# A six-layer decoder on eight cores: token-major second quantisation, wider score maxima, new issue orders

**Profile.** The page is one execution under the profiler, slowest core; times in us unless marked ns, Lnnn a source line. Parts: engine busy times, 40 slices in busy tenths (PEclk is TensorE's granted clock), DMA queues, the critical chain, the costliest instruction groups (busy, mean ns, idle before and its releaser), DMA issues.

```text
span 451.9 us, 8619 instructions; the slowest of 8 cores (445.8 to 451.9 us)
## 1 busy us (share of the span) xinstructions
PE 349.4 (77%) x3270; PEld 269.6 (60%) x3270; DVE 346.7 (77%) x784; ACT 253.9 (56%) x433; POOL 170.9 (38%) x293
## 2 busy tenths in 40 slices
PE   0889878476758887998899899999979787754126
PEld 0767646254446666676678688887867666532114
DVE  1257989969998756758698884869457796999997
ACT  2453413134227575666656555565844977989653
POOL 2664401785988572100332313314223241243320
PEclk9999989578855999999999999999998898985558
DMA  7994000102243426000163313222432300000002
GB/s 197 265 252 132 1 1 0 49 1 73 71 121 95 146 78 210 4 2 1 43 180 97 101 36 107 71 73 71 131 89 57 90 3 3 1 24 1 1 0 71
DMA packets 34530, 33.35 MB, mean 74 GB/s; under 512 B 6920, under 2 KB 32488, under 8 KB 34488
## 3 DMA queue, kind: packets, MB, share of 16 engines
q1 hardware_dynamic: 33816, 31.73, 25.1%
q10 hardware_dynamic: 672, 1.07, 0.9%
HBM read 12.40 MB, written 1.05 MB: 30 GB/s over the span
## 4 chain that ended last, share of the span: by engine, by line
DVE 37%; PE 32%; ACT 9%; POOL 9%; issue 7%; DMA 3%; SPq 2%; DVEq 0%; POOLq 0%; ACTq 0%
PE banks L1363 4%; DVE chain_m L773 4%; PE banks L1526 3%; PE banks L1400 3%; DVE chain_arena L866 3%; ACT chain_xn L1133 3%; DMA chain_mask_c<-in_mask_cols 3%; PE banks L1392 2%; PE banks L1484 2%; DVE chain_stat L761 2%; POOL chain_rs L1739 2%; DVE chain_arena L1071 2%; PE banks L1354 2%; PE banks L1380 2%; ACT chain_arena L1182 2%
## 5 line engine op out<-in xcount | busy, mean ns | idle before, releaser
L773 DVE TENSOR_REDUCE chain_m<-banks 128x4 f32<-128x512 f32 x64 | 41.8, 684 | 19.6 <-PE banks L1392 19.5
L1133 ACT ACTIVATE chain_xn<-chain_xa,chain_nm,chain_rs 128x256 f32<-128x256 f32 x48 | 27.8, 635 | 31.4 <-POOL chain_nm L1741 31.3
L1756 POOL TENSOR_TENSOR chain_arena<-chain_arena 128x512 bf16<-128x512 f32 x24 | 29.3, 1226 | 33.9 <-ACT chain_arena L1166 33.9
L1392 PE MATMUL banks<-chain_arena 96*128 96x128 bf16 (+1 forms) x384 | 31.5, 231 | 9.5 <-issue 7.3
L1182 ACT ACTIVATE chain_arena<-banks 128x1024 f32<-128x1024 f32 x32 | 32.5, 1022 | 6.5 <-PE banks L1447 6.4
L1392 PEld LDWEIGHTS banks<-chain_arena 96*128 96x128 bf16 (+1 forms) x384 | 25.5, 104 | 15.2 <-issue 10.9
L1810 POOL TENSOR_TENSOR chain_arena<-chain_arena 128x512 f32<-128x512 f32 x16 | 22.3, 1403 | 27.3 <-DVE chain_arena L910 27.2
L1736 POOL TENSOR_SCALAR chain_ng<-chain_sv 128x2 f32<-128x2 f32 x24 | 6.3, 264 | 65.8 <-DVE chain_sv L764 65.7
L1765 POOL CAST chain_m<-chain_m 128x16 bf16<-128x16 f32 x24 | 6.4, 268 | 64.2 <-DVE chain_m L773 64.1
L1400 PE MATMUL banks<-chain_arena,chain_va 128*32 128x128 f32 x768 | 27.8, 290 | 2.0 <-ACT chain_arena L1182 1.8
L1841 POOL TENSOR_TENSOR chain_arena<-chain_arena 128x256 f32<-128x256 f32 x16 | 16.5, 1031 | 33.0 <-DVE chain_arena L1071 33.0
(11 more groups left out here) (307 smaller groups left out, 1027.0 us busy)
## 6 DMA issues: line engine op xcount, KB each, us to landing
chain_arena<-chain_arena SPq DMA_DIRECT2D x144, 128.0 KB, 2.4
chain_xn<-in_ctx SPq DMA_DIRECT2D x4, 256.0 KB, 7.2
chain_xa<-in_x SPq DMA_DIRECT2D x4, 256.0 KB, 7.9
late<-in_w1t SPq DMA_DIRECT2D x1, 1024.0 KB, 14.8
f_w2t<-in_w2t SPq DMA_DIRECT2D x1, 1024.0 KB, 17.6
out<-chain_xa SPq DMA_DIRECT2D x4, 256.0 KB, 2.2
wqkv0T<-in_wqkv0T ACTq DMA_DIRECT2D x1, 768.0 KB, 7.1
wihT<-in_whh SPq DMA_DIRECT2D x1, 768.0 KB, 7.9
```

The source lines that it names most:

```text
L773: e.tensor_reduce(m, s.rearrange("p (j o) t -> p j o t", o=2), AX.X, ALU.max, negate=True).then_inc(*c.dve.now(f"{tag}_mx{u}"))
L1133: e.activation(out, source, ACT.Identity, scale=t["rs"][:, b:b + 1], bias=t["nm"][:, b:b + 1]).then_inc(*done(f"{tag}_xn{b}"))
L1392: mm = e.matmul(c.ps[:, i, c0:c0 + T], t["Sq"][0:rows, h, j, b, :], t["Sk"][0:rows, h, j, b, :], start=True, stop=True)
L1756: e.tensor_tensor(flat(t["P" + name][:, 2]), flat(t["r" + name]), flat(t["P" + name][:, 1]), ALU.subtract).then_inc(*c.pool.now(f"{tag}_{n ...
```

**Starting point.**

- median of 3 runs: 452.38 us (451.85 to 456.36)
- span of the profiled core, the slowest; all cores: 451.9 us; 445.8 to 451.9 us
- TensorE (PE) busy: 349.4 us, 77%
- VectorE (DVE) busy: 346.7 us, 77%
- ScalarE (ACT) busy: 253.9 us, 56%
- GpSimd (POOL) busy: 170.9 us, 38%
- chain that ended last: DVE 37%, PE 32%, ACT 9%, POOL 9%, issue 7%

**Reference program.**

```python
def act_quant(x):
    scale = 127.0 / jnp.clip(jnp.max(jnp.abs(x), axis=-1, keepdims=True), 1e-05)
    return jnp.clip(jnp.round(x * scale), -128, 127) / scale
def weight_quant(w):
    scale = 1.0 / jnp.clip(jnp.mean(jnp.abs(w)), 1e-05)
    return jnp.clip(jnp.round(w * scale), -1, 1) / scale
h = act_quant(layernorm(x)) @ weight_quant(w1).T   # [.., 128 tokens, 256] -> [.., 128, 1024]
h = depthwise_conv1d(h, conv_w, conv_b)            # three taps over the tokens
h = h * sigmoid(h)
x = x + act_quant(h) @ weight_quant(w2).T          # -> [.., 128, 256]
```

**Modification.**

1. In the MLP's second half the silu output is transposed, 8 float32 tiles of 128x128 for each sequence, into the chain's two banks, with tokens on partitions. VectorE takes each token's absolute maximum in one reduction over 1024 columns; ScalarE scales and adds the rounding constant in one instruction; TensorE transposes the result back; ScalarE takes the constant off and converts to bf16. The running maxima, the spreading matmul, VectorE's multiplication and VectorE's conversion are gone. In the first quantisation the transpositions take float32 that still holds the constant, and ScalarE takes it off as it copies, in place of a VectorE instruction.
2. A row maximum is taken over both banks, 1024 columns and eight heads in an instruction, in place of two over 512; so too the sum with the position bias ahead of it.
3. The small addition of epsilon in the six layer norms, and two small products with the weights' scale, are done on GpSimd.
4. All five lists of steps are new. The tables of event names, the buffer table and small edits that follow from these are left out here, and so is the middle of long runs of removed lines, which stand in the kernel before. The second entry of `rounder` holds the negated constant.

```diff
         e.bn_aggr(t["sv"][:, b, :], t["stat"][:, b, :]).then_inc(*done(f"{tag}_mv{b}"))
-    e.wait_ge(*dve(f"{tag}_mv1"))
-    e.tensor_scalar(t["rv"][:], t["sv"][:, :, 1], LN_EPS, None, ALU.add).then_inc(*done(f"{tag}_ve"))
-    yield
-def maximum(e, c, tag, u, s):
-    m = c.t["m"][:].rearrange("p b (r o) j -> p r b j o", o=2)[:, row_group(u), u // GROUPS]
-    e.tensor_reduce(m, s.rearrange("p (j o) t -> p j o t", o=2), AX.X, ALU.max, negate=True).then_inc(*c.dve.now(f"{tag}_mx{u}"))
+    yield
+def maximum(e, c, tag, v, s):
+    m = c.t["m"][:, v // 2].rearrange("p (i x o) j -> p x i j o", i=2, x=2)[:, v % 2]
+    e.tensor_reduce(m, s.rearrange("p (i j o t) -> p i j o t", i=2, j=KT, o=2), AX.X, ALU.max, negate=True).then_inc(*c.dve.now(f"{tag}_mx{v}"))
 def maxima_vector(e, c, tag):
-    for u in range(B * GROUPS):
-        e.wait_ge(*c.pe.at(f"{tag}_s{u}"))
-        maximum(e, c, tag, u, bank(c, u % 2))
+    for v in range(2 * B):
+        e.wait_ge(*c.pe.at(f"{tag}_s{2 * v + 1}"))
+        maximum(e, c, tag, v, flat(c.ps))
         yield
...
     k["need"](e, k["pos_at"]("fire_b3"))
-    def biased(u):
-        e.wait_ge(*pe(f"{tag}_s{u}"))
...
-        reduced(first + 3)
+    by_half = k["pos_bias"][:].rearrange("p (i x) j o t -> p x i (j o t)", i=2)
+    for v in range(2 * B):
+        x = v % 2
+        s = t["s"][:, 2 * x:2 * x + 2].rearrange("p i a t -> p i (a t)")
+        if v == 2:
+            e.wait_ge(*pe(f"{tag}_u0"))
+        e.wait_ge(*pe(f"{tag}_s{2 * v + 1}"))
+        e.scalar_tensor_tensor(out=s, in0=c.ps, scalar=SCALE, in1=by_half[:, x], op0=ALU.mult, op1=ALU.add).then_inc(*done(f"{tag}_bi{v}"))
+        yield
+        e.wait_ge(*dve(f"{tag}_bi{v}"))
+        maximum(e, c, tag, v, flat(t["s"][:, 2 * x:2 * x + 2]))
         yield
...
-    k["need"](e, k["weight_at"]("w2t_clamp"))
-    e.tensor_scalar(qs[:, 0, :], qs[:, 0, :], 1e-5, None, ALU.max).then_inc(*done("g_cl"))
+    e.tensor_scalar(qs[:, 0, :], qs[:, 0, :], 1e-5, 1.0 / 127, ALU.max, ALU.mult).then_inc(*done("g_cl"))
-    e.reciprocal(qs[:, 1, :], qs[:, 0, :]).then_inc(*done("g_rc"))
-    e.tensor_scalar(qs[:, 3, :], qs[:, 0, :], k["w1t_back"][:, 0:1], None, ALU.mult).then_inc(*done("g_bk"))
...
-    e.tensor_scalar(t["xqb"], t["xn"][:], -ROUND, None, ALU.add).then_inc(*done("g_q2"))
+    e.reciprocal(qs[:, 2, :], qs[:, 0, :]).then_inc(*done("g_rc"))
...
     yield from taps_vector(e, c, k, HT // 2 - 1)
-    cv = t["cv"]
-    yield from peak_vector(e, c, HT // 2 - 1)
...
-        e.tensor_scalar(t["hq"][:, :, b, :], cv[:, :, b, :], -ROUND, None, ALU.add).then_inc(*done(f"g_r2{b}"))
+    for b in range(B):
+        e.wait_ge(*pe(f"g_hT{b}"))
+        e.tensor_reduce(qs[:, 4, b:b + 1], flat(ps), AX.X, ALU.max, apply_absolute_value=True).then_inc(*done(f"g_ah{b}"))
+        e.wait_ge(*dve(f"g_ah{b}"))
+        e.tensor_scalar(qs[:, 4, b:b + 1], qs[:, 4, b:b + 1], 2e-5, 1.0 / 127, ALU.max, ALU.mult).then_inc(*done(f"g_clh{b}"))
+        e.wait_ge(*dve(f"g_clh{b}"))
+        e.reciprocal(qs[:, 6, b:b + 1], qs[:, 4, b:b + 1]).then_inc(*done(f"g_rch{b}"))
         yield
...
         e.wait_ge(*pe(f"g_o{b}"))
-        e.wait_ge(*dve("g_bkh"))
+        e.wait_ge(*pool("g_bkh"))
         e.scalar_tensor_tensor(out=x[:, b, :], in0=ps[:, b, 0:D], scalar=qs[:, 7, b:b + 1], in1=x[:, b, :], op0=ALU.mult,
...
     yield
-    if i > 1:
-        yield from peak_vector(e, c, i - 1)
     cv = flat(t["cv"][:, 2 * i:2 * i + 2])
...
     e.scalar_tensor_tensor(out=cv, in0=flat(t["th"][:, i % 2]), scalar=1.0, in1=cv, op0=ALU.add, op1=ALU.mult).then_inc(*done(f"g_si{i}"))
-    yield
-def peak_vector(e, c, i):
...
-    e.tensor_tensor(flat(t["peak"]), flat(one), flat(two), ALU.max).then_inc(*done(f"g_ax{i}"))
     yield
...
         e.activation(flat(t["th"][:, i % 2]), flat(t["cv"][:, 2 * i:2 * i + 2]), ACT.Tanh, scale=0.5).then_inc(*done(f"g_th{i}"))
-    def size(i):
-        first = 0 if i == 1 else 2 * i
...
-        e.activation(flat(t["size"][:, at:at + 2 * i + 2 - first]), flat(t["cv"][:, first:2 * i + 2]), ACT.Abs).then_inc(*done(f"g_ab{i}"))
     for i in range(HT // 2):
...
             yield
-        if i > 1:
-            size(i - 1)
-            yield
     gate(HT // 2 - 1)
     yield
-    size(HT // 2 - 1)
-    yield
-    for b in range(B):
-        v = t["cv"][:, :, b, :]
-        e.wait_ge(*dve(f"g_mu{b}"))
-        e.activation(v, v, ACT.Identity, bias=k["rounder"][:, 0:1]).then_inc(*done(f"g_ro{b}"))
+    by_tile = ps.rearrange("p i (m t) -> p (i m) t", t=T)
+    for b in range(B):
+        e.wait_ge(*dve(f"g_rch{b}"))
+        e.activation(t["cv"][:, :, b, :], by_tile, ACT.Identity, scale=t["qs"][:, 6, b:b + 1], bias=k["rounder"][:, 0:1]).then_inc(*done(f"g_ro{b}"))
+        yield
+    for b in range(B):
+        e.wait_ge(*pe(f"g_hb{b}"))
+        e.activation(t["hq"][:, :, b, :], by_tile, ACT.Identity, bias=k["rounder"][:, 1:2]).then_inc(*done(f"g_hq{b}"))
         yield
...
         e.wait_ge(*act(f"{tag}_v"))
     for v in range(2 * B):
         if v:
-            e.wait_ge(*dve(f"{tag}_mx{2 * v - 1}"))
+            e.wait_ge(*dve(f"{tag}_mx{v - 1}"))
         if v == 2 * B - 1:
             e.wait_ge(*act(f"{tag}_mT0"))
         for i, mm in scores(e, c, v, ROWS + masked):
             mm.then_inc(*done(f"{tag}_s{2 * v + i}"))
         yield
         if v == 2 * B - 2:
-            e.wait_ge(*dve(f"{tag}_mx{2 * v}"))
+            e.wait_ge(*dve(f"{tag}_mx{v}"))
             maxima_tensor(e, c, tag, k, 0)
             yield
     maxima_tensor(e, c, tag, k, 1)
...
         yield
-    e.wait_ge(*dve("g_ax"))
-    for b in range(B):
...
-    yield
+    for b in range(B):
+        e.wait_ge(*(act("g_ro0") if b else dve("g_si3")))
+        for m in range(HT):
+            mm = e.transpose(ps[:, m // 4, T * (m % 4):T * (m % 4) + T], t["cv"][:, m, b, :], k["ident"][:])
+        mm.then_inc(*done(f"g_hT{b}"))
+        yield
+    for b in range(B):
+        e.wait_ge(*act("g_hq0" if b else "g_ro1"))
+        for m in range(HT):
+            mm = e.transpose(ps[:, m // 4, T * (m % 4):T * (m % 4) + T], t["cv"][:, m, b, :], k["ident"][:])
+        mm.then_inc(*done(f"g_hb{b}"))
+        yield
     k["need"](e, k["ternary_at"]("w2t"))
     for b in range(B):
-        e.wait_ge(*dve(f"g_r2{b}"))
+        e.wait_ge(*act("g_hq1"))
         for m in range(HT):
...
     t, dve, pool, done = c.t, c.dve.at, c.pool.at, c.pool.now
     e.wait_ge(*dve(f"{tag}_mv1"))
-    e.tensor_scalar(t["ng"][:], t["sv"][:, :, 0], -1.0, None, ALU.mult).then_inc(*done(f"{tag}_ng"))
+    e.tensor_scalar(t["rv"][:], t["sv"][:, :, 1], LN_EPS, None, ALU.add).then_inc(*done(f"{tag}_ve"))
+    e.tensor_scalar(t["ng"][:], t["sv"][:, :, 0], -1.0, None, ALU.mult)
     k["need"](e, k["pos_at"]("neg_half"))
-    e.wait_ge(*dve(f"{tag}_ve"))
+    e.wait_ge(*pool(f"{tag}_ve"))
     e.tensor_tensor(t["rs"][:], t["rv"][:], k["neg_half"][:], ALU.pow).then_inc(*done(f"{tag}_rs"))
     e.wait_ge(*pool(f"{tag}_rs"))
     e.tensor_tensor(t["nm"][:], t["ng"][:], t["rs"][:], ALU.mult).then_inc(*done(f"{tag}_nm"))
```

More of the change, by code:

```diff
@@ L91 @@
     "pool": """
[L92 to L95, removed]
+        c_m2 a_pad c_va c_mask a_ve a_rs a_nm a_qk3 a_ac1 a_ac3 a_ac4 a_ac5 b_ve b_rs b_nm b_kr b_q3 b_k3 b_mb0 b_xb0
+        b_mb1 b_xb b_m1_0 b_d1_0 b_m2_0 b_m3_0 b_m1_1 b_d1_1 b_m2_1 b_m3_1 f_ve f_rs f_nm 1_ve 1_rs 1_nm 1_q3 1_k3
+        1_m1_0 1_d1_0 1_m2_0 1_m3_0 1_m1_1 1_d1_1 1_m2_1 1_m3_1 x_ve x_rs x_nm x_q3 x_k3 x_m1_0 x_d1_0 x_m2_0 x_m3_0
+        x_m1_1 x_d1_1 x_m2_1 x_m3_1 g_ve g_rs g_nm g_bk g_pad g_t21 g_t23 g_t25 g_t27 g_bkh""".split(),
     "pos_dve": """
@@ L103 @@
     "dve": """
[L104 to L110, removed]
+        a_st0 a_st1 a_mv0 a_mv1 a_qk0 a_qk1 a_qk2 a_qk4 a_qk5 a_qk6 a_mx a_sub a_sum a_cn a_sumc a_den a_rec a_fw a_f1
+        a_r1 a_f2 a_f3 a_pv0 a_pv1 a_pv2 a_pv3 a_pv4 a_pv5 a_pv6 a_ac6 a_oT a_y b_st0 b_st1 b_mv0 b_mv1 b_qr b_mx0
+        b_mx1 b_mx2 b_mx3 b_rc b_rm b_o b_y f_st0 f_st1 f_mv0 f_mv1 f_l f_top0 f_top1 f_sub f_mr0 f_mr1 f_m f_em f_s
+        f_r f_al f_w1 f_w2 f_ac f_rz f_n1 f_n2 f_n3 f_u1 f_u2 f_u3 f_sv f_y 1_st0 1_st1 1_mv0 1_mv1 1_qr 1_kr 1_bi0
+        1_mx0 1_bi1 1_mx1 1_bi2 1_mx2 1_bi3 1_mx3 1_rc 1_o 1_y x_st0 x_st1 x_mv0 x_mv1 x_qr x_kr x_mx0 x_mx1 x_mx2
+        x_mx3 x_rc x_o x_y g_st0 g_st1 g_mv0 g_mv1 g_am g_cl g_rc g_hp0 g_hp1 g_t00 g_t01 g_t20 g_si0 g_hp2 g_t02
+        g_t03 g_t22 g_si1 g_hp3 g_t04 g_t05 g_t24 g_si2 g_t06 g_t07 g_t26 g_si3 g_ah0 g_clh0 g_rch0 g_ah1 g_clh1
+        g_rch1 y0 y1""".split(),
     "pos_act": """
@@ L115 @@
     "act": """
[L116 to L120, removed]
+        c_c a_xn0 a_xn1 a_xnT a_q a_k a_v a_s a_exp a_fc b_xn0 b_xn1 b_q1 b_k1 b_q2 b_k2 b_mT0 b_mT1 b_ex0 b_ex1 b_ou0
+        b_ex2 b_ex3 b_ou1 b_oc f_xn0 f_xn1 f_xnT f_gelu f_e f_giT f_rz f_n f_hc 1_xn0 1_xn1 1_xnT 1_q1 1_k1 1_q2 1_k2
+        1_v 1_mT0 1_ex0 1_ex1 1_ou0 1_mT1 1_ex2 1_ex3 1_ou1 1_oc x_xn0 x_xn1 x_xnT x_q1 x_k1 x_q2 x_k2 x_v x_mT0 x_mT1
```

(96 more changed lines are left out.)

36 lines of the change are left out of this document (4 added, 32 removed).

**Outcome.** Slower: a run takes 0.88% more time than it did.

The changed kernel takes 457.88 us, median of 20 runs (455.15 to 461.43), the kernel before beside it 453.71 us (450.18 to 459.27). The ratio is 1.0088, 95% interval 1.0066 to 1.0111: slower by about 0.9%. The profiled execution took 461.43 us, the longest of its 20, and its slowest core spans 459.5 us, so the two traces lie further apart (7.6 us) than the medians (4.2 us). Runs in which one die was disturbed are left out of every ratio here, but not of the medians.

What follows compares the result with a forecast made beforehand. VectorE was taken to bound the last 56 us (51.2 busy), with no engine alone before that. 4 us from the MLP and 4 us from earlier VectorE savings gave 452.4 - 8 = 444 us, range 431 to 456 us.

Steps and rivals of the forecast that it cites:

- VectorE's share of the chain of waits (37%) makes 4 us likely to reach the end: Before the last stretch: of 10 us or more saved on VectorE, 4 us were expected to shorten the kernel.
- the 10 us or more: VectorE time expected to be saved before the last stretch, about 10 us from wider maxima and sums, plus the epsilon additions.
- the other side: Slower case: last chain's 32 transpositions 12.7 us in a row, maxima waiting for both banks; about 460 us; over 1% slower 0.20.
- epsilon's move: Layer norms: the epsilon additions leave VectorE, counted with its savings; no size of their own given.
- 4 us were counted on from it: MLP at the end: VectorE does 14 us less, of which only 4 us were counted as gained.
- 128 float32 transpositions ... add 35 us ... 51 us: MLP: added TensorE work, 35 us at 277 ns each or 51 us at 398 ns, mostly where TensorE has room.
- The fear of TensorE as a new bound at the end: Last stretch: about 50 us of TensorE work in 56, in a longer dependent sequence, a bound close below the old one.
- saves 0.15 us, and 64 pairs ... about 10 us: Maxima and sums with bias: one over 1024 columns replaces two over 512, saving about 10 us of VectorE across the kernel.
- the prediction's terms: VectorE's expected savings over the kernel: 14 us, nearly all in the MLP, and about 10 us from maxima and sums.

**Why the prediction was wrong.**

The prediction was 444 us, 1.9% faster; the kernel became 0.9% slower, outside the range of 431 to 456 us. All ratios here are to the kernel before.

| code | old lists | new lists |
|---|---|---|
| kernel before | 1 | 1.0323 |
| new MLP | 0.9963 | 1.0051 |
| new MLP, wide maxima | not run | 1.0045 |
| new MLP, wide maxima, epsilon on GpSimd | 1.0265 | 1.0088 (the change) |
| epsilon on GpSimd alone | 1.0193 | not run |
| wide maxima and epsilon | 1.0378 | not run |

- **The main cause.** The edits that took work off VectorE made the waits between engines longer, and the time saved on VectorE bought little against that. Put into the kernel before with its own lists, epsilon on GpSimd alone costs 1.9% and together with the wide maxima 3.8%, the new MLP alone gives 0.4%, and all the code together costs 2.7%. The new lists win 1.7% of that back, and the 0.9% is what is left. In single steps by another way the shares come out differently: MLP -0.4%, new lists +0.9% (1.0051 against 0.9963, the same code), wide maxima about nothing (1.0045), epsilon about +0.4% (1.0088, intervals that overlap). Code and lists do not simply add up, so what share of the 0.9% belongs to the lists has no single answer.
- **Why VectorE's time bought little.** From 200 to 300 us TensorE was busy for 94.6 of 100 us in the kernel before, VectorE for 76.9. Only the last 56 us were VectorE's, at 51.2 us busy. That TensorE's full stretch is what holds the gain down is read from these figures and not tested by a run of its own.
- **The step that failed: "VectorE's share of the chain of waits (37%) makes 4 us likely to reach the end".** A share of the chain was taken as an exchange rate for busy time, for the 10 us or more that the maxima and the epsilon were to save. The two together cost 3.8% in the kernel before, about 17 us, instead of giving 4, and about 0.4% in the new lists. What the chain paid for was the time from a result to its user. With epsilon on GpSimd the power in each norm starts 0.59 us after the aggregation instead of 0.28, in half or more of the 24 norms of a core, and the transposition of the maxima waits for two banks instead of one (its weight loads waited 7.3 us in all for the maxima, where it was 1.7 us). The prediction named the second only as the other side, and took epsilon's move for a gain.
- **What the prediction left out: the new lists.** It did not look at them at all. They have the scale of the second MLP weight ready at 110.1 us instead of 84.3, and the fourth chain, whose buffers lie where the weights are prepared, starts 26 us later. TensorE is then busy for 71.7 us instead of 80.0 between 100 and 200 us. That the lists cost 0.9% with the same code, the new MLP with narrow maxima, is measured. That the late start is the reason is read from the traces and not isolated: a kernel with other early lists did not bring the start forward, and took 4.7% more than the kernel before.
- **Right in direction, the MLP.** The last 56 us were bound by VectorE at 51.2 us busy; with the change it is 44.7 us, and TensorE's clock there is 0.89 instead of 0.62. But 4 us were counted on from it, and in the old lists it gives 0.4% (the interval is 0 to 0.7%), under 2 us. VectorE is then busy for 81.2 us instead of 97.4 between 339 and 452 us, and in the last 56 us no engine is full (VectorE 41.7, ScalarE 39.8, TensorE 34.8): by these figures the bound moved to the sequence of dependent steps. With the new lists and the old code VectorE is busy for 51.9 of the last 56 us, and there the MLP is worth 2.7% (1.0323 to 1.0051), part of which can be that the old MLP's steps stand in lists not made for them.
- **A size that was wrong: "128 float32 transpositions ... add 35 us ... 51 us".** They are busy for 18.4 us, and the last 56 us hold 36.6 us of TensorE work instead of about 50. The 277 ns and 398 ns are durations of instructions that overlap. Busy time divided by count gives 0.14 us in the changed kernel, and gave 23.9 / 128 = 0.19 us in the row that was read. The fear of TensorE as a new bound at the end rested on this.
- **A second size: "saves 0.15 us, and 64 pairs ... about 10 us".** Two neighbouring narrow maxima overlap too. A pair in the kernel before, then a wide one in the changed kernel:

```profile
137.88 1.28 DVE L773 TENSOR_REDUCE chain_m<-banks 128x4 f32<-128x512 f32 x2
```

```profile
133.15 1.22 DVE L771 TENSOR_REDUCE chain_m<-banks 128x8 f32<-128x1024 f32 x1 [1.98 <-PE banks L1330]
```

That is 0.06 us a pair instead of 0.15. Busy time on the maxima fell from 62.8 us (41.8 from PSUM, 21.0 from SBUF) to 58.4 us (38.9 and 19.5), and on the sums with the position bias from 21.0 to 19.5: 5.9 us in all instead of about 10. VectorE's busy time fell by 14.3 us over the whole kernel, where the prediction's terms come to 24.

**What to carry to other kernels.**

Cost a move by the path from result to user, not by busy time: 0.2 us taken off a busy engine in each of 24 norms, and put in front of another small instruction of the next engine, cost 1.9% of this kernel with its lists unchanged. For pipelined engines divide a row's busy time by its count; do not multiply its mean by a count. Where each engine runs a fixed list for several chains, read a new list too before forecasting: when each chain starts, and what it waits for. Test code and lists apart, the code in the old lists and in the new ones, since the same MLP code was worth 0.4% in one set of lists and 2.7% in another.
